# An adaLN block on one core: the second layer norm's normalising of batches 0 to 5 done by GpSimd instead of VectorE

**Profiler page.** How to read it: one execution, slowest core, us unless ns; L and a number is a source line. 1 busy time by engine, 2 the same in 40 slices (tenths; PEclk the granted TensorE clock), 3 DMA queues, 4 the chain that set the end, 5 groups by cost and what they waited for, 6 DMA issues and landing times.

```text
span 471.3 us, 6863 instructions
## 1 busy us (share of the span) xinstructions
PE 373.1 (79%) x1913; PEld 265.3 (56%) x1913; DVE 294.7 (63%) x693; ACT 234.4 (50%) x457; POOL 225.9 (48%) x210
## 2 busy tenths in 40 slices
PE   4748798777979797987985277788898988999871
PEld 4314344343544444443654277687788887888870
DVE  3455969769578787969692861344446665565651
ACT  3575768475566656652264120354545544555540
POOL 5085897748478594948510023774003522323231
PEclk9578999898889899997896555699999999999996
DMA  6914500010010101010013101564001200000000
GB/s 180 301 34 87 88 0 22 0 46 1 0 45 1 45 1 47 0 45 0 1 45 54 25 1 30 159 161 116 0 1 47 75 19 17 24 19 19 24 17 17
DMA packets 28769, 21.36 MB, mean 45 GB/s; under 512 B 6951, under 2 KB 25790, under 8 KB 28734
## 3 DMA queue, kind: packets, MB, share of 16 engines
q1 hardware_dynamic: 25616, 12.39, 10.8%
q0 software_dynamic: 3072, 8.52, 6.3%
q10 hardware_dynamic: 46, 0.01, 0.0%
HBM read 14.50 MB, written 8.52 MB: 49 GB/s over the span
## 4 chain that ended last, share of the span: by engine, by line
PE 37%; issue 25%; POOL 14%; DVE 14%; ACT 6%; DMA 1%; DVEq 0%; POOLq 0%; ACTq 0%
PE psum L1332 9%; PE psum L1166 6%; POOL out_dram L447 5%; DVE kvsum L901 3%; POOL qkv_j L402 3%; DVE xn L782 3%; DVE work L915 2%; PE psum L1341 2%; PE psum L1236 2%; PE psum L1289 2%; PE psum L1121 2%; PE psum L1157 2%; PE psum L1156 2%; PE psum L1291 1%; PE psum L1342 1%
## 5 line engine op out<-in xcount | busy, mean ns | idle before, releaser
L1332 PE MATMUL psum<-x_all,qkv_j 128*128 x728 | 99.7, 281 | 11.4 <-ACT qkv_j L673 8.1
L901 DVE TENSOR_TENSOR_SCAN kvsum<-rho,psum 128x512 f32<-128x512 f32 x64 | 77.1, 1211 | 45.1 <-POOL qkv_j L402 24.3
L1332 PEld LDWEIGHTS psum<-x_all,qkv_j 128*128 128x128 f32 x728 | 89.9, 194 | 15.6 <-issue 15.6
L402 POOL TENSOR_TENSOR qkv_j<-kvsum,qn 128x512 f32<-128x512 f32 x64 | 84.6, 1332 | 15.3 <-DVE kvsum L901 14.7
L447 POOL DMA_INDIRECT out_dram<-blk,token_of x32 | 31.1, 973 | 102.2 <-DVE blk L1037 102.2
L695 ACT ACTIVATE kT<-psum 128x256 f32<-128x256 f32 x91 | 34.9, 383 | 81.7 <-PE psum L1332 81.2
L1061 DVE TENSOR_TENSOR qT<-kT,psum 128x256 f32<-128x256 f32 x91 | 38.3, 421 | 57.1 <-ACT kT L695 48.5
L1166 PE MATMUL psum<-qkv_j,proj_j 128*128 128x512 f32 x128 | 69.8, 628 | 2.6 <-POOL qkv_j L402 2.6
L673 ACT ACTIVATE qkv_j<-w12T 128x512 f32 x91 | 56.5, 622 | 20.2 <-DVE table L1013 20.2
L1156 PE MATMUL psum<-v_hi,sel_r 128*128 128x512 f32 x64 | 50.1, 783 | 5.2 <-DVE kvsum L901 5.2
L1341 PE MATMUL psum<-w3T,qT 128*128 x182 | 40.1, 302 | 7.5 <-DVE blk L1021 3.0
(11 more groups left out here) (212 smaller groups left out, 667.5 us busy)
## 6 DMA issues: line engine op xcount, KB each, us to landing
blk<-in_L_ffn_w_dram SPq DMA_DIRECT2D x8, 256.0 KB, 4.9
token_rows<-gb_rows SPq DMA_DIRECT2D x8, 256.0 KB, 12.1
token_rows<-x_all SPq DMA_DIRECT2D x8, 256.0 KB, 3.2
token_rows<-h_row SPq DMA_DIRECT2D x8, 256.0 KB, 2.4
blk<-in_L_ffn_w_dram SPq DMA_DIRECT2D x8, 128.0 KB, 5.1
x_all<-in_L_attn_x_dram SPq DMA_DIRECT2D x1, 512.0 KB, 3.8
blk<-token_rows,token_of POOLq DMA_INDIRECT x32, 3.2
out_dram<-blk,token_of POOLq DMA_INDIRECT x32, 2.3
```

The costliest lines, as they stand in the source:

```text
L402: pool.tensor_tensor(qkv_j[pj % NW][:, :], kvsum[pj % 2][:, :], qn[pp][:, :], ALU.mult)\
L901: dve.tensor_tensor_scan(kvsum[pj % 2][:, :], rho[pp][:, :], bank[5 + pj % 2][:, :], 0.0, ALU.mult, ALU.add).then_inc(s["kvsum_done"], 1)
L1332: last = pe.matmul(bank[i % 3][:, c_ * 128:(c_ + 1) * 128], w12_now[i % 3][:, c_ * 128:(c_ + 1) * 128], x_flat[:, bass.ds(xs[i], 128)], st ...
```

**Old kernel.**

| | before |
|---|---|
| time, median of 3 runs | 471.24 us (470.47 to 473.58) |
| the profiled execution's own time | 473.0 us, span 471.3 us |
| TensorE's mean granted clock | 0.882 |
| busy: PE, DVE, ACT, POOL | 373.1, 294.7, 234.4, 225.9 us |
| L782, VectorE's normalising, 24 operations | 315 / 1296 / 1401 ns (shortest, median, longest) |
| TensorE's wait for it at L1112, 80 to 230 us | 11.1 us in 6 waits, the longest 3.1 us |

**Task.**

```python
mod = (_silu(L0_c) @ L0_wmod).reshape(L0_c.shape[0], 6, 1, -1)
sa, ca, ga, sb, cb, gb = (mod[:, 0], mod[:, 1], mod[:, 2], mod[:, 3], mod[:, 4], mod[:, 5])
...
h = _layernorm(x, axis=-1) * (1 + ca) + sa
x = x + ga * _L0_attn_ref(h, ...)      # q, k, v, gate; running sums of k*v and k; num / den; projection
h = _layernorm(x, axis=-1) * (1 + cb) + sb      # the second layer norm
x = x + gb * _L0_ffn_ref(h, ...)       # top 2 of 8 experts
```

**Modification.** The four operations of a batch, with the same operands and the same two waits, move from VectorE's program to GpSimd's. There they stand in sub-step 4 ahead of the product that makes `qn`.

```diff
@@ GpSimd, step_attn
                         wait(pool, "qn_done", b)
                         pool.tensor_tensor(qk_k[:, :], qT[p][:, :], kT[p][:, :], ALU.mult).then_inc(s["qk0_done"], 1)
+                    if j == 4 and has_late and b < B:
+
+                        wait(pool, "x2rstd_done", b - 1)
+                        wait(pool, "x2xnT_done", b - 2)
+                        for t in range(NT):
+                            last = pool.tensor_scalar(xn2[:, t, :], x_all[:, (b - 2) * NT + t, :],
+                                                      meanvar[:, t, 0:1], rstd_x2[:, t:t + 1], ALU.subtract, ALU.mult)
+                        last.then_inc(s["x2xn_done"], 1)
                     if j == 4 and has_back:
 
                         wait(pool, "invden_done", b + 1)
@@ VectorE
-            def normalise(b):
-
-                wait(dve, "x2rstd_done", b - 1)
-                wait(dve, "x2xnT_done", b - 2)
-                for t in range(NT):
-                    last = dve.tensor_scalar(xn2[:, t, :], x_all[:, (b - 2) * NT + t, :],
-                                             meanvar[:, t, 0:1], rstd_x2[:, t:t + 1], ALU.subtract, ALU.mult)
-                last.then_inc(s["x2xn_done"], 1)
-
@@ VectorE, step_attn
-                    if j == 4 and has_late and b < B:
-                        normalise(b)
```

**Effect.** Run time went up by 2.0%.

| | before | after |
|---|---|---|
| time, median of 4 runs each | 472.41 us | 482.13 us |
| ratio, 95% interval | | 1.0204 (1.0144 to 1.0263) |
| span of the profiled execution | 471.3 us | 480.3 us |
| busy: DVE, POOL | 294.7, 225.9 us | 274.9, 244.7 us |

VectorE lost 20 us of work, GpSimd gained 19 us, and the kernel became 9.7 us slower. The whole interval of the ratio lies above 1, at 1.4 to 2.6%.

What follows compares the result with a forecast made beforehand. The prediction took a ring of steps through the second norm's normalised tile to bound the kernel. From 471.2 us it subtracted 3.6 for the earlier tile and 2.0 for TensorE's clock: 465.6 us, range 461.5 to 470.5.

Steps and rivals of the forecast that it cites:

- the size of the operation: On GpSimd, one moved 128x128 operation with two scalar columns was estimated at 0.35 us, four at 1.4 us.
- the sum's first term: At the handovers to TensorE, the tile ready 1.2 us earlier in two and 0.2 to 0.3 in four: 3.6 us.
- The clock: On TensorE behind the handovers, shorter waits were to win back half of 4.1 us lost at 1.2 GHz: 2 us.
- The pace: In the attention, steps of about 26 to 28 us form a ring through the second norm's normalised tile.
- Why VectorE's operations were long: On VectorE, the four operations were long only from where they stood; the last took 1.35 us as GpSimd's product ended.
- The slack of GpSimd's later work: The division and second-norm product on GpSimd, each 1.4 us later, stay inside slack: product 2.6 us after tile, wanted at 2.8.
- The other side: Strongest way to a slower kernel: 0.7 us per operation on GpSimd, about 476 us; chance of slower 0.09.
- The forecast's slower case: At 0.7 us per GpSimd operation, the tile comes 1.1 us later in four handovers; time about 476 us.
- Its second step: In some handovers of the slower case, GpSimd's late product delays the projections by as much again as 1.1 us.

**Why the prediction was wrong.**

**The main cause.** GpSimd needs 0.79 us for one of the moved operations and 3.12 us for the four of a batch, and TensorE has the tile 3.15 us after GpSimd's last product of the old batch. With VectorE, although GpSimd's products slowed it, that was 1.6 to 1.7 us in four batches and 2.6 us in two. The path through the tile sets the pace of the attention's steps, so the tile came 7.1 us later over six batches. TensorE's longer waits were then followed by its lower clock behind four instead of two of five handovers, another 4.0 us. The first of the six steps began 1.2 us earlier in the changed kernel's profile, which leaves 9.9 us of these 11.1, against 9.7 us by the medians. With half of the columns the operation took 0.58 us and the kernel 476.9 us instead of 482.1.

**The step that failed: the size of the operation.** The forecast was 0.35 us each, taken from a one-input select on 128x128 at 0.285 us. The neighbouring row was no measure for this form. Each by itself, in GpSimd's idle time, the same form took 0.80 us at its shortest; from 64 and 512 columns, 0.36 us of it is fixed and the rest is 3.35 ns per column. So the sum's first term, the tile ready 3.6 us earlier over six batches, became 7.1 us later. The Trainium skill, "GPSIMD Engine Reference", section "Engine selection", says that GpSimd handles one-input elementwise work at roughly line rate and only two-input work about twice as slowly. The runs here do not bear that out: the one-input form took 0.80 us on GpSimd against 0.32 to 0.34 us on VectorE, and a two-input product of the same size took 0.45 us on GpSimd. The measurement decides.

**The clock went the other way.** The forecast gave back 2 us of TensorE's clock, since its waits for the tile were to shrink; 4.0 us were lost. That the clock follows the wait was right, and its sign hung on the first term. Before the change, waits of TensorE of 2.1 to 3.2 us for the tile were followed by the lower level (a granted clock near 0.5, 1.2 GHz), waits of 0.7 to 1.0 us by the upper one (2.4 GHz). After it, waits of 2.3 to 3.7 us led to the lower level and one of 0.8 us did not. Eleven matmuls then take 5.4 us instead of 2.85.

**The pace held.** The forecast said that the tile sets the pace of the steps, each of which hangs on the tile of the one before. With the operations on GpSimd behind two more of its products, instead of ahead of them, the tile came 14.0 us later over the six batches and the kernel took 498.3 us instead of 482.1.

**Why VectorE's operations were long.** The forecast said only that they were long because of where they stood, the last one beginning as a product of GpSimd ended. The place was right; what it left out is the next product, which had just begun. With VectorE normalising as before, GpSimd's next product held back until it was done, and nothing else changed, the operations' median fell from 1296 to 336 ns, GpSimd lost 0.68 us per batch, and the kernel took 458.9 us against 473.7 us, 3% less. The Trainium skill, "SBUF — State Buffer", section "Who interferes with whom", says that VectorE's `tensor_scalar` can run in a mode that takes the SBUF ports which it shares with GpSimd, and that whichever starts first then shuts the other out for a whole instruction. The traces agree: in the second handover before the change the fourth operation took 1.35 us and ended 0.1 us after a product of GpSimd, the last line here, that had started ahead of it.

```profile
111.81 4.02 DVE L782 TENSOR_SCALAR xn<-x_all,meanvar,rstd_x 128x128 f32<-128x128 f32 x4
113.23 1.26 POOL L390 TENSOR_TENSOR qn<-work 128x512 f32<-128x512 f32 x1
114.45 1.30 POOL L396 TENSOR_TENSOR blk<-hc,blk 128x512 f32<-128x512 f32 x1
```

All 14 long operations (1.3 to 1.4 us) ended 0.1 us after a product of GpSimd; the other 10 took 0.32 to 0.34 us. In 13 of the 14 the product had started first; in one, in the third handover, the trace puts its start 0.04 us after the operation's.

**The slack of GpSimd's later work held.** Its product that makes `qn` and the next one, `xh`, were to be 1.4 us late, and nothing was to wait for them. They were 2.4 to 3.1 us late, counted from GpSimd's last product of the old batch, and still TensorE did not wait for `xh` at the key projection (its first matmul on `xh`) in any of the handovers. Where TensorE ran fast, the margin was down to 0.3 us: the product ended at 177.96 us, the projection began at 178.23 us.

**The other side was named, but too small.** The forecast's slower case, 0.7 us per operation and 476 us, had the later tile right, though the operation took 0.79 us. Its second step, the late `xh` delaying the projections, did not happen, and it left out the clock, which took 4 us.

**What to carry to other kernels.**

When a short operation is slow because another engine works beside it, first try to let it run alone: one wait gave 3%, moving the work to the other engine cost 2%. Before work moves to GpSimd, measure the very form there; a row of another operation, even a plainer one of the same size, is no price. Count what a longer wait does to TensorE's clock together with the wait itself.

**What the hardware showed that I had not expected.**

On GpSimd the normalising with two scalar columns (0.80 us on 128x128) is dearer than a product of two tiles (0.45 us). With constants in place of the columns it is still 0.64 us. With one column and one operation it was 0.61 us at its shortest, and up to 1.03 us while VectorE worked on the routing.

That a wait of 0.68 us on GpSimd could win 14 us of span (471.3 to 456.9) was the larger surprise: 7.8 us came from the tile, 3.8 us from the clock behind the first five handovers, and 2.4 us from behind the sixth. The tile's share is what eight operations of VectorE, no longer beside a product of GpSimd, give at 1.0 us each.
